# Reordered loads and statistics in the first stage of a gated convolution, routing and attention kernel

**Profile.** One profiled execution on the slowest core, in us unless ns is written; L12 is line 12 of the kernel. 1 busy time (PEld: TensorE's weight loads), 2 busy tenths in 40 slices (PEclk: granted clock), 3 DMA queues, 4 the chain that ended last, 5 costly groups with the idle time before them and its releaser, 6 DMA issues.

```text
span 611.1 us, 8672 instructions; the slowest of 8 cores (599.3 to 611.1 us)
## 1 busy us (share of the span) xinstructions
PE 550.6 (90%) x3297; PEld 377.9 (62%) x3297; DVE 514.3 (84%) x755; ACT 267.0 (44%) x308; POOL 275.8 (45%) x215
## 2 busy tenths in 40 slices
PE   1748889999999999999799999999999889888998
PEld 1525667787887888887457744444545446556675
DVE  2659599999999999999788469999887788899983
ACT  2738222223222233221463301114556659799890
POOL 0343787787876688650023100016667630400400
PEclk9979999999999999999899989999999959999999
DMA  6767268899797888893300600000000110000000
GB/s 161 205 174 121 64 64 129 102 126 113 107 115 111 89 99 94 99 100 36 86 1 2 165 25 1 1 0 2 0 1 0 33 38 2 1 3 1 2 19 18
DMA packets 24098, 38.37 MB, mean 63 GB/s; under 512 B 3605, under 2 KB 8469, under 8 KB 24058
## 3 DMA queue, kind: packets, MB, share of 16 engines
q1 hardware_dynamic: 23482, 37.76, 39.6%
q10 hardware_dynamic: 576, 0.07, 0.1%
HBM read 37.14 MB, written 0.69 MB: 62 GB/s over the span
## 4 chain that ended last, share of the span: by engine, by line
PE 32%; DVE 13%; issue 3%; ACT 2%; POOL 0%; DVEq 0%; ACTq 0%
PE psum L983 13%; DVE sb_work L1841 3%; PE psum L1655 3%; PE psum L1644 2%; PE psum L1690 2%; PE psum L1041 2%; PE psum L1010 2%; DVE sb_choice L1215 1%; PE psum L1034 1%; DVE sb_x L1157 1%; PE psum L1673 1%; ACT sb_region_b L2145 1%; PE psum L1065 1%; ACT sb_region_b L2154 1%; PE psum L988 1%
## 5 line engine op out<-in xcount | busy, mean ns | idle before, releaser
L610 POOL TENSOR_TENSOR sb_region_c<-sb_region_a,sb_region_b 128x2048 f32<-128x2048 f32 x30 | 112.4, 3749 | 41.2 <-DVE sb_kv_low L682 40.1
L665 PE MATMUL psum<-sb_kv_high,sb_windows_high 128*128 128x512 f32 x320 | 125.6, 393 | 5.6 <-issue 2.9
L983 PE MATMUL psum<-sb_region_d,sb_region_b 128*128 128x512 f32 x256 | 125.4, 615 | 0.9 <-DVE sb_work L1310 0.9
L665 PE MATMUL psum<-sb_kv_high,sb_windows_low 128*128 128x512 f32 x320 | 124.6, 389 | 0.0
L665 PE MATMUL psum<-sb_kv_low,sb_windows_high 128*128 128x512 f32 x320 | 124.5, 389 | 0.0
L584 ACT CAST sb_kv_high<-sb_region_c 128x2048 fp32r<-128x2048 f32 x30 | 57.2, 1908 | 152.4 <-PE psum L665 144.2
L1841 DVE TENSOR_SCALAR_CACHE_REDUCE sb_work<-psum,sb_small 128x1024 f32<-128x1024 f32 x64 | 79.4, 1277 | 3.9 <-PE psum L1644 2.3
L707 DVE TENSOR_TENSOR sb_region_c<-psum,sb_turned_ctx 128x2048 f32<-128x2048 f32 x31 | 71.0, 2292 | 5.6 <-PE psum L665 2.7
L682 DVE TENSOR_TENSOR sb_kv_low<-sb_region_c,sb_kv_high 128x1792 fp32r<-128x1792 f32 x30 | 71.7, 2389 | 3.1 <-ACT sb_kv_high L584 3.1
L665 PEld LDWEIGHTS psum<-sb_kv_high,sb_windows_high 128*128 128x128 f32 x320 | 60.0, 188 | 21.0 <-issue 8.8
L712 DVE TENSOR_REDUCE sb_region_a<-sb_region_c 128x256 f32<-128x2048 f32 x31 | 70.5, 2274 | 0.0
(11 more groups left out here) (267 smaller groups left out, 853.5 us busy)
## 6 DMA issues: line engine op xcount, KB each, us to landing
sb_windows_high<-k_parts SPq DMA_DIRECT2D x32, 256.0 KB, 5.9
sb_windows_low<-k_parts SPq DMA_DIRECT2D x32, 256.0 KB, 7.7
sb_x<-x SPq DMA_DIRECT2D x4, 1024.0 KB, 8.0
sb_region_c<-ctx SPq DMA_DIRECT2D x16, 256.0 KB, 6.7
sb_turned_ctx<-ctx_turned SPq DMA_DIRECT2D x32, 128.0 KB, 2.9
sb_region_d<-L_xattn_Wkv SPq DMA_DIRECT2D x4, 512.0 KB, 4.6
sb_keys<-L_ffn_weight SPq DMA_DIRECT2D x1, 1024.0 KB, 8.3
sb_x<-L_ffn_expert_w SPq DMA_DIRECT2D x1, 1024.0 KB
```

The costliest lines, as they stand in the source:

```text
L610: nc.gpsimd.tensor_tensor(four(m.kv[g]), v[:, :, g, :].unsqueeze(2).to_broadcast(shape), c[:, :, g, :].unsqueeze(3).to_broadcast(shape), A ...
L665: last = nc.tensor.matmul(m.psum[:, NC * u + lc, :], weights, rows[:, u, chunk], start=(mc == 0 and n == 0), stop=(mc == lc and n == len(p ...
L983: last = nc.tensor.matmul(out[:, u, :], cT[:, c, t, :], m.w_kv[:, c, column:column + D], start=(c == 0), stop=(c == NC - 1 and n < NT))
```

**Starting point.**

| what | value |
|---|---|
| time, median of 3 runs (lowest to highest) | 608.32 us (607.79 to 610.42) |
| the profiled execution's own time | 613.17 us |
| its span, slowest core (all cores 599.3 to 611.1) | 611.1 us |
| PE (TensorE matmul) busy | 550.6 us, 90% |
| DVE (VectorE) busy | 514.3 us, 84% |
| ACT (ScalarE) busy | 267.0 us, 44% |
| POOL (GpSimd) busy | 275.8 us, 45% |
| first stage, up to the first convolution matmul, core 7 | 63.88 us |
| PE busy in 35 to 40 us, core 7 | 0.00 us |

**Task.**

```python
x = x + tanh(g_xattn[0]) * _L0_xattn_ref(_layernorm(x), L0_xattn_k, fside_S2_0, ctx_2048, ctx_2048, 8)
x = x + tanh(g_ffn[0])   * _L0_ffn_ref(_layernorm(x), ...)          # 16 experts, each takes its top 128 tokens
x = x + tanh(g_xattn[1]) * _L1_xattn_ref(_layernorm(x), ctx_2048, ...)  # 16 heads, rounded q, k, v and weights
x = x + tanh(g_ffn[1])   * _L1_ffn_ref(_layernorm(x), ...)          # ternary weight

def _L0_xattn_ref(v, k, bias, x1, x2, num_heads):      # 32 groups of 8 rows
    kv = vr[:, :, :, None, :] * x2r[:, :, None, :, :]
    y = irfft(rfft(kv, n=2 * L) * rfft(k, n=2 * L))[..., :L]   # causal convolution along the 512 columns
    y = y + kv * skip
    return einsum('bhijl,bhil->bhjl', y, x1r).reshape(B, D, L)
```

**Modification.** The first quarter of x is loaded as two halves of two tiles, each with a signal of its own, before the identity; VectorE takes the moments of the first two tiles when the first half is there. The keys are loaded behind the first two context tiles. The ninth context tile (index 8) is loaded before x's fourth quarter instead of after it and after the small constants, and the small constants go behind the first loads of windows and turned context. The moments of x's second quarter come after the skip product of tile 2 and no longer before that of tile 0.

```diff
--- before.py
+++ after.py
@@ -240,6 +240,7 @@
     ident_loaded = sem("ident_loaded")
     gates_loaded = sem("gates_loaded")
     small_loaded = sem("small_loaded")
+    x_first = sem("x_first")
     k_loaded = sem("k_loaded")
     k_high_ready = sem("k_high_ready")
     k_low_ready = sem("k_low_ready")
@@ -298,15 +299,20 @@
         def load_x(g):
             sp.dma_start(m.x[:, tiles_of(g), :], x_dram[:, tiles_of(g), :]).then_inc(x_loaded[g], 16)
 
+        def load_first(signal, half):
+            tiles = slice(TILES[half[0]], TILES[half[1]] + 1, TILES[half[1]] - TILES[half[0]])
+            sp.dma_start(m.x[:, tiles, :], x_dram[:, tiles, :]).then_inc(signal, 16)
+
         def load_c(n):
             u = n % C_BUFFERS
             sp.dma_start(m.c_stage[:, u, :], c_dram[TILES[n]]).then_inc(c_loaded[u], 16)
 
+        load_first(x_first, (0, 1))
+        load_first(x_loaded[0], (2, 3))
         sp.dma_start(m.ident[:], io["identity"]).then_inc(ident_loaded, 16)
-        sp.dma_start(m.k_rows, io["k_reversed"]).then_inc(k_loaded, 16)
-        load_x(0)
         load_c(0)
         load_c(1)
+        sp.dma_start(m.k_rows, io["k_reversed"]).then_inc(k_loaded, 16)
 
 
         sp.wait_ge(x_loaded[0], 16)
@@ -321,10 +327,6 @@
         sp.wait_ge(c_loaded[5], 16)
         load_c(6)
         load_c(7)
-        sp.wait_ge(x_loaded[2], 16)
-        load_x(3)
-        for dst, src in smalls:
-            sp.dma_start(dst, src).then_inc(small_loaded, 16)
         for t in range(C_BUFFERS, NT):
 
 
@@ -332,6 +334,8 @@
             sp.wait_ge(skip_ready, t - C_BUFFERS + 1)
             load_c(t)
             if t == C_BUFFERS:
+                sp.wait_ge(x_loaded[2], 16)
+                load_x(3)
                 sp.wait_ge(k_low_ready, 1)
                 for part, rows in enumerate(m.k_parts_of_rows):
                     sp.dma_start(io["k_parts"][part], rows.bitcast(F32)).then_inc(k_stored, 16)
@@ -341,12 +345,16 @@
             load_windows(sp, m, io, g)
         for g in range(2):
             load_turned_ctx(sp, m, io, g)
+        for dst, src in smalls:
+            sp.dma_start(dst, src).then_inc(small_loaded, 16)
 
     def vector(dve):
         def moments(g):
 
-            dve.wait_ge(x_loaded[g], 16)
+            dve.wait_ge(x_first if g == 0 else x_loaded[g], 16)
             for n in range(GROUP * g, GROUP * (g + 1)):
+                if n == 2:
+                    dve.wait_ge(x_loaded[0], 16)
                 nc.vector.bn_stats(m.stats[:, TILES[n], :], m.x[:, TILES[n], :]).then_inc(stats_done, 1)
             for n in range(GROUP * g, GROUP * (g + 1)):
                 dve.wait_ge(stats_done, n + 1)
@@ -393,7 +401,6 @@
         moments(0)
         dve.wait_ge(k_high_ready, 1)
         nc.vector.tensor_tensor(m.k_parts_of_rows[1], m.k_rows, m.k_parts_of_rows[0].bitcast(F32), ALU.subtract).then_inc(k_low_ready, 1)
-        moments(1)
         dve.wait_ge(gates_loaded, 16 * len(gating))
         dve.wait_ge(gates_ready, 1)
         for g in range(GROUPS):
@@ -401,6 +408,8 @@
                 if t == NT - 1:
                     first_low()
                 skip_product(t)
+                if t == 2:
+                    moments(1)
                 if t >= 2:
                     skip_gate(t - 2)
                 if t == FIRST_AT:
```

**Outcome.** Change in run time: -1.0%.

| kernel | time | ratio to the kernel before, 95% interval | mean of the 8 cores' spans, profiled execution |
|---|---|---|---|
| before | 608.8 us | | 606.2 us |
| the change | 602.51 and 603.09 us | 0.9899 (0.9859 to 0.9939) | 598.3 us |

The change makes the kernel 1.0% faster, 6.1 us of 608.8 us. The profiled execution of before took 613.17 us, 4.4 us above its median, and its cores' spans have a mean of 606.2 us, where the timed runs have 603.7 us; so its trace shows the faults of the first stage somewhat larger than usual; differences of time are therefore taken from the timed runs, and the traces are used for where they lie.

A forecast was written before the change was run, and what follows sets the result against it. TensorE is taken as busiest from the first convolution matmul at 63.88 us, so earlier gains reach the end nearly whole: 2.9 us (the wait) plus 1.0 us (the start) sum to 3.9 us, giving 604.4 us, range 602.3 to 607.8 us.

The forecast's parts named there:

- Gains before the first convolution matmul reach the end whole: From the first convolution matmul at 63.88 us TensorE is busiest and nothing is altered, so earlier gains or losses stay nearly whole.
- the term for the wait: Before the first convolution matmul: ninth context tile issued ahead of x's fourth quarter, TensorE's 6.80 us idling shrinks; 2.9 us gained.
- the way to the other side: First stage: tenth tile issued from 32 us, there at 41 us; time about 611.5 us; chance of over 0.5% slower 0.05.
- The other half of that way: First stage: second moments come 2 us later and delay every group of tiles after them; part of the 611.5 us case.
- The small term: At the start: x first saves at most 1.5 us before normalisation, later second moments give part back; 1.0 us gained.

**Why the prediction was right in direction and range, and where it was off.**

The main cause: six small constant loads, 204 KB in about 1200 packets under 2 KB, some 960 of them under 512 B, stood in SyncE's queue ahead of a context tile that TensorE was about to transpose, and delayed it by about 4 us. Moved behind the first windows and turned context and nothing else changed, they brought the time from 608.6 to 604.2 us; together with the ninth context tile ahead of x's fourth quarter it was 602.7 us, and the whole change gave 602.5 and 603.1 us.

- Forecast: 604.4 us, 3.9 us gained, 602.3 to 607.8 us. Measured: 6.1 us gained. The direction and the place, the wait of 6.80 us for the ninth tile, were right.
- Gains before the first convolution matmul reach the end whole: right. From there to the end the cores took 544.7 us as a mean, before and after.
- The mis-sized step is the term for the wait, put at 2.9 us. It counted how much sooner the tenth normalisation could follow the ninth, and there it was near: 4.4 us before, 1.66 us after, as means of the cores, 2.8 us. It took what follows as merely shifted. But from the tenth normalisation to the convolution the cores took 21.4 us before and 17.5 us after, another 3.9 us. The profiled execution of before was a long one; the kernels with only the start, or only the second moments, changed keep the wait too, were profiled within 0.9 us of their medians, and took 3.8 and 2.9 us for the first step and 21.6 and 21.4 us for the rest. So the first step was worth 1.3 to 2.8 us and the rest about 4 us. The late loads reordered alone, the ninth tile ahead and the small loads last, gave 5.9 us of time (608.6 to 602.7 us).
- The 3.9 us come from VectorE, whose order of work puts the moments of x's fourth quarter behind the gating of a sum that TensorE had queued behind the late tile's transposition. On core 7 of before VectorE stood idle 7.33 us for that sum:

```profile
43.58 0.75 DVE L373 SCALAR_TENSOR_TENSOR sb_skip<-psum,sb_gates,sb_region_c 128x512 f32<-128x512 f32 x1 [7.33 <-PE psum L466]
44.19 0.88 PE L454 MATMUL psum<-sb_ident,sb_region_c 128*128 128x128 f32 x4
44.25 2.46 DVE L350 BATCH_NORM_STATS2 sb_stats<-sb_x 128x6 f32<-128x512 f32 x4
...
54.42 1.90 ACT L515 CAST sb_kv_high<-sb_region_d 128x2048 fp32r<-128x2048 f32 x1 [1.32 <-DVE sb_region_d L384]
```

  These last moments started at 44.25 us, 1.9 us after the tenth normalisation; on core 5 of the changed kernel they started at 34.26 us, 2.3 us ahead of it. From them to the first convolution matmul VectorE is busy without a break in both kernels. The view by stretches, of core 7 before and then of core 5 after, has the busy time of PE, PEld, DVE, ACT and POOL, and as its last three columns the granted clock, the DMA share and the GB/s:

```profile
44.25:63.88 19.63, 15.69 (x82) 10.02 (x80) 19.57 (x30) 14.63 (x23) 7.26 (x6) 0.99 0.73 126
```

```profile
34.26:53.98 19.72, 15.65 (x80) 9.74 (x81) 19.67 (x30) 16.29 (x27) 8.92 (x9) 1.00 0.78 151
```

  This distance is 19.61 to 19.63 us on the eight cores of before and 19.67 to 19.77 us on those of the changed kernel. So the late tile cost what it kept the last moments back: they start at 41.90 us before and at 33.89 us after, as means of the cores, 8.0 us sooner, and the first convolution matmul comes 7.9 us sooner. The forecast followed the normalisations on ScalarE and not VectorE's queue.
- TensorE was also slower behind the wait. The same view for 35 to 45 us, core 7 before and then core 5 after:

```profile
35.00:40.00 5.00, 0.00 (x0) 0.00 (x0) 1.25 (x2) 1.28 (x2) 3.54 (x4) 0.79 0.88 257
40.00:45.00 5.00, 4.28 (x15) 3.14 (x16) 1.42 (x3) 1.87 (x3) 0.59 (x1) 0.53 0.18 68
```

```profile
35.00:40.00 5.00, 4.71 (x24) 2.70 (x23) 4.97 (x14) 5.00 (x10) 4.74 (x5) 1.00 0.29 88
40.00:45.00 5.00, 4.29 (x28) 2.99 (x26) 5.00 (x5) 5.00 (x10) 2.35 (x2) 1.00 0.99 130
```

  After 6.80 us without a matmul the clock was 0.53 in 40 to 45 us, near its lower level, 1.2 of 2.4 GHz, where it was 1.00 in the changed kernel; four transpositions took 1.12 us there and 0.65 us in the changed kernel. This costs time only up to the last moments, as VectorE alone sets what follows. From the late tile's transposition to the last moments all eight cores of before took 3.53 us, at a clock of 0.50 on seven of them. With only the small loads moved last, core 0 had a wait of 1.67 us, kept its clock and took 2.22 us. Core 7 of before, then that core 0:

```profile
40.72:44.25 3.53, 3.53 (x11) 2.39 (x12) 0.67 (x2) 1.30 (x2) 0.00 (x0) 0.50 0.07 28
```

```profile
34.16:36.38 2.22, 2.22 (x14) 1.69 (x15) 1.33 (x2) 0.37 (x1) 2.14 (x4) 1.00 1.04 400
```

  So the lower clock cost about 1.3 us of the 8.0 us. The wait itself fell from 6.2 to 0.8 us, as means of the cores.
- The forecast named the ninth tile's place as the cure and the small loads in passing. The place alone took the time only from 609.3 to 607.6 us, as the tenth tile then waited 4.6 to 6.5 us. That is the way to the other side that the forecast had named, a tenth tile in the ninth's stead; it does not happen in the whole change, as the small loads are no longer in front of that tile. The forecast expected the tenth tile less than a microsecond late there, and it was 0 to 0.94 us late on six cores and 1.23 and 2.35 us on two. The other half of that way, second moments that delay every later tile, did not come about either: they cost nothing by themselves (608.9 us).
- The small term, 1.0 us for the start, was wrong: alone it gave 609.1 us against 608.6 us, ratio 0.9975 to 1.0014. The first normalisation came 2.2 us earlier in the changed kernel, more than the 1.5 us that the forecast allowed it, but the fifth at 22.89 us against 22.87 us. The second quarter and the third context tile are still to be loaded then, and the second moments now wait for a product that needs that tile: on core 5 TensorE waited for it until 17.82 us, and the second moments ran from 18.54 us, where on core 7 of before they ran from 18.64 us (as means of the cores from 18.35 and 17.58 us). That nothing at all of an earlier start is left at the end is what the timed runs say; step by step it was not followed.

On the DMA side the Trainium skill, page "DMA: Bandwidth & Descriptors", section "Bandwidth", says that transfers under 64 KB are dominated by their descriptors. Four of the six small loads are under 64 KB and two are of 64 KB. This case agrees in that bytes do not explain the delay: at the 7.5 us that the 1024 KB of the fourth quarter took to land, 204 KB would be about 1.5 us by an estimate, and the tile came 12.6 - 8.6 = 4.0 us later than with tiny loads in their stead. The same page, section "Queues, rings and completion order", says that each DMA engine takes descriptors of a queue's ring in order; with the small loads in front of it, the ninth or the tenth tile, whichever stood behind them, was the late one in these runs.

**What to carry to other kernels.**

A load that nobody needs for hundreds of microseconds (the first of these six was read at 293.9 us on core 7 of before) is not free because it is small: look at what stands in the queue behind it, and when that is asked for. When one engine waits in a pipeline of five, the price is not only the shift of the next step: find the engine that is busy without a break from there to the end of the stage, here VectorE, and ask how much later its first piece of that work starts. When a change does several things at once, one run per part tells which of them pays; here two of the four did, and the smallest-looking of them the most.

**What was not expected of the hardware.**

Small loads cost the load behind them time by what they put into the DMA engines, and not measurably by being issued: six loads of 204 KB together delayed it by about 4 us, while six loads of 64 bytes in their place, issued in 1.87 us, left the time unchanged at 604.4 us against 604.2 us without them. Their packets of at most 512 B account for only about 1.1 us of each engine's time on core 7 of before, so most of that delay is still to be explained.

The cores differ: in one execution of before, the wait for the ninth tile was 2.8 us on one core and 6.0 to 7.4 us on the others, and the first convolution matmul came at 56.11 us there and at 60.10 to 63.88 us elsewhere. The metric is the slowest core, so one good core does not help it. With the change the first convolution matmuls lay between 51.60 and 55.15 us, a spread of 3.6 us in place of 7.8 us. Why the good core waited less was not tested.
